# Criss-cross attention: row pairs applied on half arrays among the value products, the next image loaded and projected within the present one

**Trace summary.** How to read it: one execution, slowest core, us unless ns; L and a number is a source line. 1 busy time by engine, 2 the same in 40 slices (tenths; PEclk the granted TensorE clock), 3 DMA queues, 4 the chain that set the end, 5 groups by cost and what they waited for, 6 DMA issues and landing times.

```text
span 3635.1 us, 67569 instructions
## 1 busy us (share of the span) xinstructions
PE 3124.2 (86%) x24064; PEld 2678.0 (74%) x24064; DVE 2283.0 (63%) x2648; ACT 1952.8 (54%) x3347; POOL 1407.7 (39%) x903
## 2 busy tenths in 40 slices
PE   6988989898897988979879798897978979789796
PEld 5777777777777777777767777787777877778776
DVE  5566665766657656576565765657556575565755
ACT  4645556455564555645456454565545645456453
POOL 4434344333344333443334433344333443344432
PEclk9999999999999999999999999999999999999998
DMA  4392653927539275392743927448283482835736
GB/s 142 82 267 88 169 187 86 294 61 183 178 84 290 58 182 177 91 287 62 191 166 91 284 61 209 146 121 256 70 211 132 126 252 70 228 121 134 238 76 203
DMA packets 514379, 577.63 MB, mean 159 GB/s; under 512 B 37344, under 2 KB 431072, under 8 KB 514016
## 3 DMA queue, kind: packets, MB, share of 16 engines
q1 hardware_dynamic: 493536, 539.36, 51.4%
q10 hardware_dynamic: 20480, 33.57, 3.4%
HBM read 270.80 MB, written 268.44 MB: 148 GB/s over the span
## 4 chain that ended last, share of the span: by engine, by line
PE 64%; issue 9%; DMA 9%; DVE 6%; ACT 4%; POOL 4%; ACTq 2%; SPq 1%; DVEq 0%; POOLq 0%
PE ps L413 14%; PE ps L414 14%; PE ps L415 14%; DMA v_ring<-v_dram 8%; PE ps L467 6%; PE ps L468 5%; PE ps L517 4%; PE ps L519 4%; PE ps L518 4%; POOL split_lo L311 3%; DVE xs L756 2%; ACT split_hi L539 2%; ACTq L546 2%; DVE split_lo L311 1%; DVE more_lo L311 1%
## 5 line engine op out<-in xcount | busy, mean ns | idle before, releaser
L311 POOL TENSOR_TENSOR split_lo<-xs,split_hi 128x1024 fp32r<-128x1024 f32 x288 | 743.6, 2584 | 1227.7 <-ACT split_hi L539 958.3
L413 PE MATMUL ps<-wv_hi,split_hi 128*128 128x512 f32 x2048 | 829.2, 405 | 104.4 <-POOL split_lo L311 104.4
L706 DVE SCALAR_TENSOR_TENSOR v_rows<-ps,v_mul,v_rows 128x512 f16<-128x512 f32 x512 | 376.6, 748 | 723.9 <-ACT v_rows L598 721.9
L415 PE MATMUL ps<-wv_hi,split_lo 128*128 128x512 f32 x2048 | 825.9, 403 | 0.0
L414 PE MATMUL ps<-wv_lo,split_hi 128*128 128x512 f32 x2048 | 823.3, 402 | 0.0
L598 ACT ACTIVATE v_rows<-ps,v_mul 128x512 f16<-128x512 f32 x512 | 346.0, 682 | 543.6 <-PE ps L415 542.3
L539 ACT ACTIVATE split_hi<-xs 128x1024 fp32r<-128x1024 f32 x368 | 385.7, 1052 | 387.3 <-PE ps L415 296.0
L413 PEld LDWEIGHTS ps<-wv_hi,split_hi 128*128 128x128 f32 x2048 | 396.1, 193 | 211.9 <-issue 106.2
L517 PE MATMUL ps<-pt,v_ring 128*128 128x128 f16 x2048 | 383.2, 229 | 193.3 <-DMA v_ring<-v_dram 171.3
L766 DVE SCALAR_TENSOR_TENSOR xs<-ps,out_mul,xs 128x512 f32<-128x512 f32 x512 | 369.2, 775 | 256.6 <-PE ps L519 256.1
L414 PEld LDWEIGHTS ps<-wv_lo,split_hi 128*128 128x128 f32 x2048 | 395.6, 193 | 95.6
(11 more groups left out here) (91 smaller groups left out, 6220.8 us busy)
## 6 DMA issues: line engine op xcount, KB each, us to landing
xs<-x_dram SPq DMA_DIRECT2D x256, 512.0 KB, 8.4
v_dram<-v_rows SPq DMA_DIRECT2D x1024, 128.0 KB, 2.4
v_ring<-v_dram SPq DMA_DIRECT2D x512, 256.0 KB, 6.4
out_dram<-xs SPq DMA_DIRECT2D x256, 512.0 KB, 6.5
k_high<-k_high ACTq DMA_DIRECT2D x128, 128.0 KB, 2.6
k_low<-k_low ACTq DMA_DIRECT2D x128, 128.0 KB, 3.0
wv_t_sb<-wv_t_dram SPq DMA_DIRECT2D x1, 1024.0 KB, 6.8
wv_sb<-wv_dram SPq DMA_DIRECT2D x1, 1024.0 KB, 9.5
```

The source lines that it names most:

```text
L311: eng.tensor_tensor(by_row(slot("lo", s)), x_tiles(m, rows_of(s)), by_row(slot("hi", s)).bitcast(F32), ALU.subtract).then_inc(lo_split_poo ...
L413: pe.matmul(dst, lh, rh, start=(c == 0), stop=False)
L415: last = pe.matmul(dst, ll, rh, start=False, stop=(c == CH - 1))
L706: dve.scalar_tensor_tensor(out=v_tile(m, t)[:, :, P:2 * P], in0=v_bank(t), scalar=v_mul[:, 0:1], in1=v_tile(m, t)[:, :, 0:P], op0=ALU.mult ...
```

**Starting point.**

| what | value |
|---|---|
| time, median of 3 runs | 3632.91 us (3629.74 to 3633.43) |
| profiled execution | 3636.92 us, span 3635.1 us |
| TensorE matmul busy | 3124.2 us (86%), 24064 matmuls |
| TensorE weight loads busy | 2678.0 us (74%) |
| VectorE busy | 2283.0 us (63%) |
| ScalarE busy | 1952.8 us (54%) |
| GpSimd busy | 1407.7 us (39%) |
| granted TensorE clock, mean | 0.96 |
| DRAM read, written | 270.80 MB, 268.44 MB |

**Computes.**

```python
q = einsum('bchw,oc->bohw', x, Wq) + bq      # 64 channels
k = einsum('bchw,oc->bohw', x, Wk) + bk      # 64 channels
v = einsum('bchw,oc->bohw', x, Wv) + bv      # 512 channels
e_h = where(diag, -1e30, einsum('bchw,bcgw->bhwg', q, k))
e_w = einsum('bchw,bchu->bhwu', q, k)
att = softmax(concatenate([e_h, e_w], axis=3), axis=3)
out = gamma * (einsum('bcgw,bhwg->bchw', v, att[..., :h])
               + einsum('bchu,bhwu->bchw', v, att[..., h:])) + x
```

**Patch.** A row pair or column pair is applied by 48 matmuls over 64 rows and 64 columns, alternating between the lower and the upper half of the partitions, without the zeros; ten row pairs are applied between the value tiles 13 to 22, four between tiles 24 to 29, the last two after the values. The low parts of the probabilities move from GpSimd to VectorE and each part is one instruction. A unit is 8 rows of the image instead of 4 rows of each half. The next image is loaded two units at a time during the value tiles, where row pairs are applied and stored, and the last two units among the columns; four of its projections stand between column pairs. Keys for the column similarities are read as pairs of neighbours. The row values are stored to DRAM by four transfers per tile instead of two.

```diff
@@ constants
-    EXP_AT = 5
-    EARLY = 2
...
+    PT_RING = 4
+    MORE_QK = {6: 0, 9: 1, 12: 2, 15: 3}
...
+    EARLY_PAIRS = {13 + n: n for n in range(10)} | {24: 10, 25: 11, 28: 12, 29: 13}
+    SET_AT_TILE = {11: 0, 15: 1, 19: 2, 26: 3, 27: 4, 28: 5, 30: 6}
+    SET_AT_PAIR = {15: 7}
+    LOAD_AT_TILE = {17: 0, 21: 1, 26: 2}
@@ sync
+                    if following and v in LOAD_AT_TILE:
+                        n = LOAD_AT_TILE[v]
+                        sp.wait_ge(out_mm, b * PAIRS + 4 * n + 4)
+                        sp.wait_ge(v_stored[n], b * 512 + 512)
+                        for i in (2 * n, 2 * n + 1):
+                            load(b + 1, 1 - m, i)
+                for stored_part in v_stored:
+                    sp.wait_ge(stored_part, b * 512 + 512)
+                for p in range(ROW_PAIRS):
+                    columns(b, p)
+                    if following and p == RING:
+                        for i in (6, 7):
+                            load(b + 1, 1 - m, i)
@@ tensor
-                            keys = [col_keys(pair, part) for part in (k_high[m], k_low[m])]
+                            queries = q_cols[:, t]
+                            keys = [ap(part[:, pair:pair + 1], [(HALF, 2), (W, H), (1, 2)])
+                                    for part in (k_high[m], k_low[m])]
...
+            def apply(b, m, q):
+                g, k4 = divmod(q, 4)
+                if k4 == 0:
+                    pe.wait_ge(pt_lo, b * SETS + g + 1)
+                if q < ROW_PAIRS:
+                    pe.wait_ge(v_lo, b * TILES + whole_at(q) + 1)
+                    if q >= 2:
+                        pe.wait_ge(added, b * (2 * PAIRS) + 2 * (q - 1))
+                    values_of = [v_tile(m, whole_at(q) - 2), v_tile(m, whole_at(q))]
+                else:
+                    p = q - ROW_PAIRS
+                    pe.wait_ge(col_loaded[p % RING], b * (ROW_PAIRS // RING * 32) + (p // RING + 1) * 32)
+                    pe.wait_ge(added, b * (2 * PAIRS) + 2 * (q - 1 if p < 2 else q - 2))
+                    values_of = [v_ring[:, p % RING, a] for a in range(2)]
+                for a, v in enumerate(values_of):
+                    for c in range(CH):
+                        first = 64 * (2 * c + a) if q < ROW_PAIRS else 256 * a + 64 * c
+                        for p_part, v_part in ((0, 0), (1, 0), (0, 1)):
+                            for k in range(2):
+                                line = slice(64 * k, 64 * k + 64)
+                                probabilities = pt[line, g % PT_RING, p_part, P * k4 + 64 * a:P * k4 + 64 * a + 64]
+                                last = pe.matmul(ps[:, out_bank(q) + k, first:first + 64],
+                                                 v[line, c, P * v_part:P * v_part + P], probabilities,
+                                                 start=(p_part == 0 and v_part == 0), stop=(v_part == 1))
+                last.then_inc(out_mm, 1)
+
+            def image(b, m, following):
+                similarities(b, m)
+                pe.wait_ge(qk_lo, b * UNITS + UNITS)
+                for v in range(TILES):
+                    values(b, v)
+                    if v in SET_AT_TILE:
+                        transposes(b, SET_AT_TILE[v])
+                    if v in EARLY_PAIRS:
+                        apply(b, m, EARLY_PAIRS[v])
+                for q in range(len(EARLY_PAIRS), ROW_PAIRS):
+                    apply(b, m, q)
+                    if q in SET_AT_PAIR:
+                        transposes(b, SET_AT_PAIR[q])
+                for i in range(ROW_PAIRS):
+                    apply(b, m, ROW_PAIRS + i)
+                    if following and i in MORE_QK:
+                        qk_split(b + 1, MORE_QK[i])
+                if following:
+                    for s in range(len(MORE_QK), SPLITS):
+                        qk_split(b + 1, s)
+                    pe.wait_ge(added, b * (2 * PAIRS) + 2 * PAIRS)
@@ scalar
+            def probabilities_high(b, g):
+                act.wait_ge(pt_mm, b * SETS + g + 1)
+                if g >= PT_RING:
+                    act.wait_ge(out_mm, b * PAIRS + 4 * (g - PT_RING) + 4)
+                act.activation(pt[:, g % PT_RING, 0], ps[:, PT_BANK, :], ACT.Copy).then_inc(pt_hi, 1)
...
+            def image(b, m, following):
+                for j in range(2):
+                    v_high(b, m, j)
@@ vector
+            def probabilities_low(b, g):
+                dve.wait_ge(pt_hi, b * SETS + g + 1)
+                dve.tensor_tensor(pt[:, g % PT_RING, 1], ps[:, PT_BANK, :], pt[:, g % PT_RING, 0],
+                                  ALU.subtract).then_inc(pt_lo, 1)
...
+                    if following and i in LOW_AFTER:
+                        split_next(b + 1, 1 - m, LOW_AFTER[i], False)
+                    if following and i in LARGEST_AFTER:
+                        largest(b + 1, 1 - m, LARGEST_AFTER[i])
```

More of the change, by code:

```diff
@@ L48, in criss_cross, with whole_at @@
     PIX = H * W
-    assert CQ == 64 and H == W == 64 and C == CH * P and bqk.shape[0] == P
+    assert CQ == 64 and H == W == 64 and C == CH * P and B % 2 == 0 and bqk.shape[0] == P
     UNITS = 8
[L51 to L59, removed]
-    EXP_AT = 5
-    EARLY = 2
-    ALL_SPLITS = 2 * SPLITS - EARLY // 2
-    QK_SLOTS = 4
-    RING = 4
[L66 to L69, removed]
+    ORDER = (0, 4, 1, 5, 2, 6, 3, 7)
+    U_PIX = 8 * W
+    SPLITS = 2 * UNITS
+    S_PIX = U_PIX // 2
+    TILES = HALF
+    GROUPS = 8
+    SETS = 8
+    ROW_PAIRS = 16
+    PAIRS = 2 * ROW_PAIRS
+    V_BANKS = 3
+    RING = 4
+    PT_RING = 4
+    MORE_QK = {6: 0, 9: 1, 12: 2, 15: 3}
+    LOW_AFTER = {4: 1, 8: 3}
+    LARGEST_AFTER = {2: 0, 6: 1, 10: 2}
+    LARGEST_IN_QK = {1: 3, 3: 4, 5: 5}
+    LARGEST_LATE = (6, 7)
+    AHEAD = 4
     POOL_QK = (0, 2, 5, 8, 11, 14)
[L71 to L74, removed]
     STATS = 12
-    PITCH = W + 2
-    v_dram = nc.dram_tensor("v_dram", (H, PITCH, 2 * C), F16, kind="Internal").ap()
+    LINE = 2 * HALF * 2 * C + 2048
+    def whole_at(p):
+        return p + 2 + 2 * (p // 2)
+    EARLY_PAIRS = {13 + n: n for n in range(10)} | {24: 10, 25: 11, 28: 12, 29: 13}
+    SET_AT_TILE = {11: 0, 15: 1, 19: 2, 26: 3, 27: 4, 28: 5, 30: 6}
+    SET_AT_PAIR = {15: 7}
+    LOAD_AT_TILE = {17: 0, 21: 1, 26: 2}
+    v_dram = nc.dram_tensor("v_dram", (H, LINE), F16, kind="Internal").ap()
     with ExitStack() as ctx:
@@ L243, in by_row, with rows_of @@
[L243 to L259, removed]
+        def rows_of(m, first, n):
+            return xs[m][:, :, first:first + n, :].rearrange("p c h w -> p c (h w)")
@@ new lines, in qk_rows, with v_split_rows, unit_of, unit_of_q @@
+        def qk_rows(m, s):
+            return rows_of(m, 8 * ORDER[s // 2] + 4 * (s % 2), 4)
+        def v_split_rows(m, j):
+            return rows_of(m, first_row(2 * j), 4)
+        def unit_of(part, i):
+            return part[:, U_PIX * ORDER[i]:U_PIX * ORDER[i] + U_PIX]
+        def unit_of_q(part, i):
+            a, first = divmod(8 * ORDER[i], HALF)
+            return ap(part[:, P * first + W * a:P * first + W * a + 1], [(P, 8), (1, W)])
+        def by_row(part):
+            return part.rearrange("p (h w) -> p h w", w=W)
@@ new lines, in criss_cross, with wait_qk_split, wait_v_split @@
+        N_POOL = len(POOL_QK) + SPLITS
+        N_DVE = SPLITS - len(POOL_QK)
+        def wait_qk_split(eng, b, s):
+            eng.wait_ge(hi_split, b * (2 * SPLITS) + s + 1)
+            n = sum(by_dve(s) == by_dve(i) for i in range(s + 1))
+            if by_dve(s):
+                eng.wait_ge(lo_split, b * N_DVE + n)
+            else:
+                eng.wait_ge(lo_split_pool, b * N_POOL + n)
+        def wait_v_split(eng, b, s):
+            eng.wait_ge(hi_split, b * (2 * SPLITS) + SPLITS + s + 1)
+            eng.wait_ge(lo_split_pool, b * N_POOL + len(POOL_QK) + s + 1)
@@ new lines, in wait_qk_slot, with wait_v_slot, qk_low @@
+        def wait_qk_slot(eng, b, s, first):
+            if s >= 4:
+                eng.wait_ge(qk_mm, b * SPLITS + s - 3)
+            elif not first and s < 2:
+                eng.wait_ge(v_mm, b * TILES - 2 + 2 * s)
+            elif not first:
+                eng.wait_ge(pt_mm, b * SETS)
+        def wait_v_slot(eng, b, s):
+            if s < 2:
+                eng.wait_ge(qk_mm, b * SPLITS + SPLITS - 3 + s)
+            else:
+                eng.wait_ge(v_mm, b * TILES + 2 * s - 2)
+        def qk_low(eng, b, m, s, first):
+            hi, lo = qk_slot(s)
+            eng.wait_ge(hi_split, b * (2 * SPLITS) + s + 1)
+            eng.wait_ge(x_loaded[s // 2], b * 16 + 16)
+            wait_qk_slot(eng, b, s, first)
+            eng.tensor_tensor(lo, qk_rows(m, s), hi.bitcast(F32), ALU.subtract).then_inc(
+                lo_split if by_dve(s) else lo_split_pool, 1)
@@ L357, in next_unit @@
-            def next_unit(b, m, i):
-                sp.wait_ge(out_mm, b * TILES + ROWS * (i + 1))
-                load(b + 1, 1 - m, i)
-            def store(b, m, c, q):
```

(217 more changed lines are left out.)

527 lines of the change are left out of this document (176 added, 351 removed).

**Forecast.** It took TensorE to set most stages, which run one after another per image. 8 + 8 + 10 + 5 - 9 = 22 us per image, times 16, 352 us less, gave 3290 us, range 3080 to 3520.

**Outcome.** New time over old: 1.0542, so slower.

The changed kernel takes 3832.57 us (3820.82 to 3834.08, 4 runs) against 3633.17 us before: 1.0542 times as long, 95% interval 1.0519 to 1.0565.

What follows compares the result with a forecast made beforehand.

Steps and rivals of the forecast that it cites:

- The row part: Row pair applications: if half matmuls run beside each other, the row half, now 21 us, shrinks to about 11, 10 saved.
- The hand-over: Where one image is handed to the next, TensorE stalls; loading and projecting the next image earlier saves 8 us per image.
- The gap ahead of the values: TensorE's stall ahead of the value products: first value splits ready before the similarities end save 8 us per image.
- Keys as neighbours: Column similarities, 64 matmuls in 18 us per image: keys read as neighbouring pairs may give 5 us.
- Open store and reload: Between last value tile and first column pair only two row pairs remain, exposing a store and a load: 9 us back.
- The strongest way to slower: Half matmuls don't overlap, each still 0.055 us; rows grow 21 us, columns outgrow transfers by about 10: about 3940 us; slower 0.12.

**Why the prediction was wrong.**

It forecast 22 us less per image and 3290 us; measured are 11.8 us more and 3832.57. The stages named below are cuts of one image's time, means of 13 images: projections to queries and keys, similarities, values, rows, columns, and the hand-over from the last column addition to the first key part of the next image.

**Main cause.** Of the 31 us of gains forecast (8 + 8 + 10 + 5) 4.9 came, because the work that left the rows and the hand-over went into the value stage, in which TensorE was already at work for 10.0 of 10 us, and was paid in full there; and 16.8 us were lost in other stages, where 9 were forecast. The value stage grew by 22.0 us per image (95.6 to 117.6), the row stage shrank by 19.0 (23.4 to 4.4) and the hand-over by 7.9 (13.0 to 5.1). With the row pairs taken out of the value stage again it took 101.8 us: 15.8 us are the row pairs and their transposes; 6.2 are there without them, in a stage that now has all 32 value tiles, two of which (24 matmuls at 0.23 us, 5.5 us) stood in the hand-over before. Lost are 10.6 us from the last row addition to the last column addition and 6.2 in the projections and similarities. 22.0 - 19.0 - 7.9 + 10.6 + 6.2 = 11.9, the 11.8 but for rounding. Moving the row pairs thus saved 3.2 us and laid open 5.1 of waiting for the first column; the rest of the loss came from elsewhere.

**The row part, forecast 10 us saved.** This is the step that failed first: it took time saved on TensorE for time saved. Half arrays do overlap: 48 matmuls take 0.87 us instead of 1.3, near the half that was forecast. But VectorE had as much to do in the row stage of before: 1.88 us after its last work on the values its 32 additions began and ran for 21.18 us without a gap, 23.1 of the 23.4 us, beside 21 us of TensorE's matmuls:

```profile
1991.47 21.18 DVE L756 SCALAR_TENSOR_TENSOR xs<-ps,out_mul,xs 128x512 f32<-128x512 f32 x32 [1.88 <-PE ps L519]
...
1995.00:2005.00 10.00, 9.76 (x172) 9.53 (x170) 10.00 (x16) 5.46 (x15) 3.93 (x4) 1.00 0.98 295
```

So a shorter matmul could hardly shorten that stage, and among the values each row pair costs TensorE 15.8 / 14 = 1.1 us with its transposes instead of the 0.7 forecast. The matmul before a row pair is followed after 0.32 us instead of 0.23, and the first one behind it after 0.34. The Trainium skill, "TensorEngine Tiling (Array Packing)", section "Tiling Modes", says that tiles work in parallel and that a change of the tiling mode drains TensorE; the trace agrees with the first, with 0.87 us for 48. The 0.1 us at each change fit the second but don't show it: behind four whole-array transposes in the kernel before, the first matmul is also followed after 0.32 us. Row pairs: 19.0 - 15.8 = 3.2 us saved instead of 10.

**The hand-over, forecast 8 us saved.** The number came out, 7.9, by luck. The prediction counted as a stall a stretch in which TensorE worked 7.86 of 10 us, and most of that work was the two value tiles, between the first and the second projection and so ahead of the first key part:

```profile
1829.86 0.63 PE L413 MATMUL ps<-wv_hi,split_hi 128*128 128x512 f32 x1
...
1836.05 0.28 PE L413 MATMUL ps<-split_hi,wqk_hi 128*128 128x256 f32 x1
...
1839.91 0.76 DVE L675 SCALAR_TENSOR_TENSOR k_low<-ps,bqk_sb,k_high 64x512 fp32r<-64x512 f32 x1
```

They filled 5.8 of the 13.0 us on average. The change moves them among the values, which the sum didn't price: there they cost 5.5 us of the 6.2 that no row pair explains, so 1.7 of the 7.9 remain. After the change the hand-over waits for the first store of the output, and TensorE stands 6.77 us in it, time in which the two tiles would about have fitted; that wasn't tried:

```profile
1937.84 0.68 ACT L509 ACTIVATE q_parts<-ps,bqk_sb 64x512 fp32r<-64x512 f32 x1 [17.06 <-DMA out_dram<-xs]
...
1941.17 0.58 PE L360 MATMUL ps<-split_hi,wqk_hi 128*128 128x256 f32 x1 [6.77 <-DVE k_low L603]
```

**The projections and similarities, not priced: 6.2 us lost.** The projections took 29.4 us instead of 26.4. Taking three reductions of 2.28 us from VectorE there gave 1.2 us, and extra matmuls in idle stretches that raised the mean clock from 0.870 to 0.931 gave nothing (31.2). What paces the projections stays open. The row half of the similarities went from 9.2 to 12.3 us, and the trace names both parts. TensorE waits 2.5 us per image for ScalarE to take the first sums away, 0.8 before, because ScalarE now makes the two early value splits first:

```profile
1973.85 1.06 ACT L489 ACTIVATE split_hi<-xs 128x1024 fp32r<-128x1024 f32 x1 [3.63 <-issue]
...
1974.82 1.04 ACT L489 ACTIVATE split_hi<-xs 128x1024 fp32r<-128x1024 f32 x1
...
1975.88 1.56 ACT L529 ACTIVATE s_row<-ps 64x256 f32<-64x256 f32 x4
...
1976.70 0.38 PE L395 MATMUL ps<-k_high,q_parts 128*128 128x256 f32 x1 [2.16 <-ACT s_row L529]
```

And the granted clock there is 0.85 instead of 1.00: per image some 15 more of its matmuls start 0.21 us apart, at the lower level of the clock, instead of 0.12: 1.4 us. No run took the splits away again, so this is read from the trace alone.

**The gap ahead of the values, forecast 8 us saved.** It stayed: 5.80 us of waiting for a low part made by GpSimd, 6.63 before. Having the first two splits ready only moves the wait to the fifth tile, the first of the third split. ScalarE had its high part ready by 2009.58 us, so its place was free, but TensorE, which waits for the low part, went on only at 2019.15; the low part of a later split began 0.08 us after its high part and took 2.41:

```profile
1986.69 0.38 POOL L805 PARTITION_ALL_REDUCE amax_all<-amax_p  x1 [5.83 <-issue]
...
2008.53 1.05 ACT L489 ACTIVATE split_hi<-xs 128x1024 fp32r<-128x1024 f32 x1
...
2015.63 7.78 POOL L802 TENSOR_TENSOR split_lo<-xs,split_hi 128x1024 fp32r<-128x1024 f32 x2 [28.57 <-ACT split_hi L489]
2028.22 2.41 POOL L802 TENSOR_TENSOR split_lo<-xs,split_hi 128x1024 fp32r<-128x1024 f32 x1 [4.81 <-ACT split_hi L489]
```

In both kernels it is GpSimd's first subtraction behind its all-reduce of the largest value; whether that is the reason wasn't tried.

**Keys as neighbours, forecast 5 us saved.** The column similarities took 18.1 us before and 18.2 after, the same 0.28 us per matmul. The 5 us rested on no row.

**Open store and reload, forecast 9 us lost.** Measured are 10.6 from the last row addition to the last column addition, but only half of it in the way forecast: 5.1 of waiting for the first column, and 5.5 in the columns, of which 4.6 go when the last two image units are loaded behind the columns (3761.65 us). The reload as a whole isn't the cause: without it the kernel before gained 16.2 us per image and the changed one 13.0, and the changed one stayed 15.0 us per image the slower of the two. There the columns took 32.0 us against 23.7, paced by VectorE, which in the changed kernel has three reductions and two splits of the next image to do between its additions.

The strongest way to slower named another mechanism (halves that don't overlap, 3940 us), and that didn't happen.

**What to carry to other kernels.**

Before a stage is made faster or emptied, find its pacer by adding up every engine's own work in it: here TensorE's 21 us and VectorE's 21.2 us stood side by side, and making only one of them shorter is worth next to nothing. Work that is moved beside other work is free only if the engine it needs is idle in that stage; read its busy share in a window of that stage, not over the span, and price it in full where it reads 10 of 10. Before a stretch is called a stall, look at what the engine does in it: of the 7.9 us that the hand-over gave, 5.5 came back where its two value tiles went. And an engine that makes something early makes something else late: the two value splits held up the similarities.

**What the runs showed of the hardware.**

- Two half-array streams overlap almost fully: 48 matmuls of 64 rows and 64 columns in 0.87 us, each with its own weight load.
- Half arrays seem sensitive to what else runs: with the row pairs behind the values, while the DMA share was 1.05, TensorE stood 14.8 us in one image for nothing that the profile shows, up to 4.9 us at a time, and the row stage took 30.5 us against 23.4 with whole arrays, which worked 9.76 of 10 us at a DMA share of 0.98. The cause wasn't tried.
- For 256 columns of keys that lie 256 bytes apart a matmul takes 0.28 us, and reading them in pairs of 8 bytes changes nothing; the row similarities and projections of the same size start 0.12 us apart at the full clock.
- The mean granted clock fell from 0.96 to 0.87, mostly where TensorE waited, and that was not the main cost: raised to 0.931 by matmuls in idle stretches, the time was 3845 us. In the row half of the similarities, where those matmuls hardly raised it, it accounts for some 1.4 us per image.
